# Score products of four strips in one step in a four-layer transformer kernel, with a new loading order and new engine orders

### What does this kernel compute?

```python
# layer 0: adaptive layernorm, 16 heads of 64, MLP of 512
mod = silu(c) @ W_mod + b_mod
x = x + g_msa * attention(modulate(layernorm(x)))        # softmax(q k^T / 8) v
x = x + g_mlp * (gelu(modulate(layernorm(x)) @ W1 + b1) @ W2 + b2)
# layer 1: rmsnorm with film, one head of 128, MLP of 512
x = x + softmax(Q K^T * 128**-0.5) V @ proj_w + proj_b
x = x + mlp(film(rmsnorm(x)))
# layer 2 (the third): adaptive layernorm, 16 heads of 8, MLP of 512
scores = einsum('bqhd,bkhd->bhqk', Q, K) / sqrt(8)
x = x + gate1 * (softmax(scores) V @ Wo + bo)
x = x + gate2 * mlp(...)
# layer 3 (the last): graph attention to the first 20 tokens, 16 heads of 8, two directions
aff = einsum('bnhd,bmhd->bnhm', qh, kh) / sqrt(8)
w = softmax(where(mask, aff, NEG) + label_bias)
out = einsum('bnhf,hgf->bnhg', einsum('bnhm,bmf->bnhf', w, kv), Wout) + bout
x = x + relu(self_feat + out[0] + out[1])
```

### What was edited?

- Layer 2's scores: one step S2 writes all four strips to four banks, where two steps wrote two strips each. The transposes have a step for each strip, and so have the exponentials.
- Layer 3's scores: TensorE writes all four strips in its first step (u3, k = 0); its second step does nothing. The other engines still work by pairs of strips.
- Filling transposes: 12, 2, 2 and 3 in place of 10, 1, none and 2. The first modulation product has 128 columns in place of 4.
- Loads: x of group 1 goes to the sync engine's queue, ahead of the first q and k weights; x of group 3 follows these and x of group 2 the first v weights.
- The order of steps on all four engines, and the dealing of banks, are new throughout.

```diff
-def back_steps(size):
+def back_steps():
     steps = norm_steps(4) + [Step("kq2", 0, ["k2", "q2"], ["k2", "q2"]), Step("v2", 0, ["v2"], ["v2"])]
-    for s in range(2 * size + 1):
-        for what, lag in (("S2", 0), ("T2", 1), ("T2'", 1), ("E2", 0)):
...
+    steps.append(Step("S2", 0, [("A", u) for u in range(S4)], [("A", 0)]))
+    for u in range(S4):
+        if u + 1 < S4:
+            steps.append(Step("E2", u, [], [("A", u + 1)]))
+        steps.append(Step("T2", u, [("T", u)], [("T", u)]))
+    steps.append(Step("V2", 0, ["a2_0"], ["a2_0"]))
...
     for k in range(5):
-        both = [("S3", 2 * k), ("S3", 2 * k + 1)] if k < 2 else [("T3", k - 2)] if k < 4 else ["a3"]
-        steps.append(Step("u3", k, (["vb"] if k == 0 else []) + both, (["vb"] if k == 0 else []) + both))
+        begins = ["vb"] + [("S3", u) for u in range(S4)] if k == 0 else [] if k == 1 else [("T3", k - 2)] if k < 4 else ["a3"]
+        ends = ["vb", ("S3", 0), ("S3", 1)] if k == 0 else [("S3", 2), ("S3", 3)] if k == 1 else begins
+        steps.append(Step("u3", k, begins, ends))
...
 ORDERS = {
     "PE": (
-        "AsCADAADADBAADDAADBDDDACBDADBDABADDAADDADDeABCADDDBDDAsCADADACBDBACDDeeDBCADsCADBDDBBAAACBDDCAACAeCs"
...
-        "VSSTLLUTSSTVUbUUbTVTTUUUTUbTVbVTUUVbTTTUUUTVTVUTVTUVTUUTfUTfcfUUcfUbUfUUcdbdcdcdbdffcfdcdcdbfcd"
+        "ACADBAeBACBeABBBACBABABACCBeCCBBBCBCBAACACBCAsACAABCBBBDCBCAeBACeCBBBACCACCDABBCBACCsABBBAsBDsDCCDBC"
...
+        "SMUSSSTTSMUSSMMVTTVTUSTVSUVbbUVTVUTTUbUVcVUcVbVVcVcVUVcUUUbVVVVddVdbVdVVVdVbcfffcffbdddcffbdfcf"
...
-        condT = sb("condT", [D, 2, 32])
+        condT = sb("condT", [D, 2, D])
...
+            load(w[1].x_res[:, 0:SIZES[1], :], group(t["x"], 1), x_in[1])
             load(w_qkv[:, 0:2, 0:2, :], w_qkv_in[:, 0:2, 0:2, :], qkv0_in)
+            load(w[3].x_res[:, 0:SIZES[3], :], group(t["x"], 3), x_in[3])
             load(w_qkv[:, 0:2, 2:3, :], w_qkv_in[:, 0:2, 2:3, :], v0_in)
-            for g in range(2, NG):
-                load(w[g].x_res[:, 0:SIZES[g], :], group(t["x"], g), x_in[g])
+            load(w[2].x_res[:, 0:SIZES[2], :], group(t["x"], 2), x_in[2])
...
-            act.dma_start(w[1].x_res[:, 0:SIZES[1], :], group(t["x"], 1)).then_inc(x_in[1], 16)
...
-                            fill(P.bank("q_0"), 2)
+                            fill(P.bank("q_0"), 3)
...
                     elif what == "S2":
-                        b = k // 2
-                        if k % 2 == 0:
-                            pe.wait_ge(*km_ready.nth(g, b))
-                        banks_free(P, drained=["q2"] if k == 0 else [], empty=[("A", u) for u in (2 * k, 2 * k + 1)])
+                        pe.wait_ge(*km_ready.nth(g, 0))
+                        banks_free(P, drained=["q2"], empty=[("A", u) for u in range(S4)])
                         for n in range(2):
-                            for u in (2 * k, 2 * k + 1):
+                            for u in range(S4):
...
-                        if k < 2:
-                            banks_free(P, drained=[f"q3_{d}" for d in range(2)] if k == 0 else [], empty=[("S3", u) for u in (2 * k, 2 * k + 1)])
+                            banks_free(P, drained=[f"q3_{d}" for d in range(2)], empty=[("S3", u) for u in range(S4)])
                             for d in range(2):
-                                for u in (2 * k, 2 * k + 1):
+                                for u in range(S4):
...
-            fill(ps[7], 10)
+            fill(ps[7], 12)
             pe.wait_ge(cond_in, 16)
             pe.transpose(ps[0][:, B:2 * B], cond_raw[:, :], ident[0:B, 0:B])
-            fill(ps[7], 1)
+            fill(ps[7], 2)
...
             pe.wait_ge(mod0_in, 16)
+            fill(ps[7], 2)
             pe.wait_ge(cond_ready, 1)
             for m in range(2):
-                ins = pe.matmul(ps[1][:, m * B:(m + 1) * B], w_mod[:, m, :], condT[:, 0, 0:B], start=True, stop=True)
+                ins = pe.matmul(ps[1][:, tok(m)], w_mod[:, m, :], condT[:, 0, :], start=True, stop=True)
```

More of the change, by code:

```diff
@@ L157 @@
 for _g in range(NG):
-    STEPS.update({FRONTS[_g]: front_steps(SIZES[_g]), MIDS[_g]: mid_steps(), BACKS[_g]: back_steps(SIZES[_g]), ENDS[_g]: end_steps()})
+    STEPS.update({FRONTS[_g]: front_steps(SIZES[_g]), MIDS[_g]: mid_steps(), BACKS[_g]: back_steps(), ENDS[_g]: end_steps()})
 ENGINES = ("PE", "DVE", "ACT", "POOL")
@@ L168 @@
     "PE": (
-        "AsCADAADADBAADDAADBDDDACBDADBDABADDAADDADDeABCADDDBDDAsCADADACBDBACDDeeDBCADsCADBDDBBAAACBDDCAACAeCs"
-        "DAACAACDCBBACMMMBBCBAMJeseeBJMBBJsBMMJJMMBJJCCJCBCCJCMeBBBJMCBBBCJMMJJMCCJCeJBCBCJCBMJMBMJCBJCCJBJCJ"
-        "MKMJKCMKJJKCLSSKKMKSMSLLSKMLLSMLKKLSKSMKLVVSVSLKLVSLVSKLVSLVKLVKVKKKLLVKLVSLKKLSVKSLVSLKKLTSVTSTLSTT"
-        "VSSTLLUTSSTVUbUUbTVTTUUUTUbTVbVTUUVbTTTUUUTVTVUTVTUVTUUTfUTfcfUUcfUbUfUUcdbdcdcdbdffcfdcdcdbfcd"
+        "ACADBAeBACBeABBBACBABABACCBeCBBBCBCBAACACBCAsACAABCBBBDCBCAeBACeCBBBACACCACDABBCBACCsABBBAsBDsDCCDBC"
@@ L173 @@
+        "AAACACDBCAAeBsDAsDBCCACCAACBADKDDADJKDKeeCJKJCeDJLKLKJDKDJJLKDJLDLKKDLLKDKLJJKJDKLDLDJJLDKKLJKJLLKDD"
+        "LJDLJKLDDKDKLJDKJKLDLDDKKTJJDTJLJDLTMJMTMJLMSMSTTSTLLSSUUTSTMMTSTUMUSMSUMMSSMMMMSUMTSMTMUMSMTMUUSUTU"
+        "SMUSSSTTSMUSSMMVTTVTUSTVSUVbbUVTVUTTUbUVcVUcVbVVcVcVUVcUUUbVVVVddVdbVdVVVdVbcfffcffbdddcffbdfcf"
     ),
     "DVE": (
-        "AsAsAsDADADCAABDDBADDDBADDAADDCABDDAAABADDDDBCDADDBDDAADCADDAADeBBABCCDCDDADAeCCABBBCDAeeADBeADDeAAC"
-        "CCsADeAAADMCBBMCBCMMABMAJsMJeCJBJsMBBJJMMBJCCMBBCJBJCCJBBMBCJCCCCMBJMMBBJMJMCJBJeBCJBBCCCJCJMBJCJBCK"
@@ L177 @@
-        "MMKJCKJMKJKJSCKLSMSLKLSMKMSKMLLSKLMVKLSSLVSLVKLLKVVKLVVLSSSKLSKVLKKKLKLVVSKVKLLSKSLVSLVKKTTLSTVSSLTS"
-        "VSTLTLUTSSUVbUTTUVUTTUbTUTbUVbTUUVVVTUUVTTUbVTTTTUUVTTUUfTfUbUfbUcUfcfUUUcdfdfcdcdcddcdbffcddcb"
+        "AAsBsABBCACABBACBBDABBCABACCBBBACBCBCBCBCAAAACABCACCBBDABeCCBABCsBBBBAAeADeACCCBCACABBBeACeCADDABCDs"
+        "ACCBDBAeCBACACCsDseBCAAAADBDKCeADKADDCJDKJCJCJKJKLKDeJDLDKJLLLLKKJJKDLDDKJDKLLKJKLDDKKJLDJLDJKLDDLJK"
+        "JLLKDJKDLDDKJDJLKDLDDJLKKKJTDLLTJJDMTMMJTJSTLLSTSLMMTSSUMTSUMMUMSSMMSMSMUMSTSSMTTUMUUMTTMUMMSMUUTUSM"
@@ L179 @@
+        "MSUSTSMSTTSSSUTMVTTSVUVSTTUVbUTbVUVUTbVUcUcVUVbUVVUVcbVcbcVUVbdVdVdVVcVVdVVdVcffdfdffffdbbcfdcf"
     ),
     "ACT": (
[L181 to L184, removed]
+        "AAABBBCBBAABCBCAAABBDCCBBBABCACBBBACCDCBDACCAAAsABCeBBCCAeCCBBABAeACCBCeABBAeBCBsCBABsACBeDACBeDCCBC"
@@ L185 @@
+        "DAsAABCACsADDBADCAACCDCeCADDCDCADBABAKCKJJDDKDsKKJLJJLKLJLLKKDKJKKDJDDKKDLLJLDLKJJLKJJJKLLDKKLLKJKDL"
+        "DJDJJLLDJLJLKJeDKDDDDLDKDJKKJTTDLLDTJTLMLMJSLMMSMMUMMTTSUSUSTTTSSUMTSMMSMMMSSMTMSTUSTUMSMUMTUMUUTMSU"
+        "MTMSMSUUSSMSVTSTUUVSUVTVTTVTSSUVUUVbbUVVVVVbTbVUTVUUVVVcccbUdVdVcbVVVcVVfdcbbfddcfcdddfffffdbcf"
     ),
     "POOL": (
-        "ADBADBDDBDDADAACADBADAAsADDADDDADCAAAADCCCDDDDBADAADABDCAeDDBABssCDeBBAADDDeCDDDABCAABDAeCeeDDDCDACA"
-        "BseAAMBBBMAAsCMAMMCBeBMACBACJJMJCBCMBBJJMBCMJJBCJCBBMBJCMMJBJCCCCCBMBJBBMBJCMJJCMMJJCCJBJJJJJBBCCCCJ"
@@ L189 @@
-        "BKMJCKKKMSSCLSLLKKMLSMLKSMKMSSLSLKKKMVVSLKLKVSVKLSLLSKSLVSVLVVVLVSKKLLKKKKLLKVSSVSeLVLKLLSSKKSTTTTSV"
-        "VSLLVUUSTTUUbTUVUUTUVTVVVUVTTTbUbTUVUTTUUTTUbVbTfUfTUTUUsUfTbfTbUUTTUcUdcfdcbdfccffdcddcbddccdf"
+        "ABABAAABBBABCCBCCCBBAABBBDBDDDAssAABDADBCCCCCADCAABCBBCCBADeCAeACBBBCCABACBBBCBCeBCAseAABBBBBsBeBCAC"
+        "CCACBACeAAABCAAACCeCCeDCACAKDAADKACJCssLKLJJLDJDLJKJKDLDKDDDKDKKDJLKeKLJDDJKLLKKKDLLLDDDJJJJKKJDDJKL"
+        "JLJLKDKJDDDDLKLKDJLLLKJDJLDKKJTDLMMTLMMJMJJTTSSSMMLTMSLUSMSTTMMTMUTSSMSMUUTMTTSUSMSMUUSMTTTTMUUUUSSS"
@@ L191 @@
+        "SMMUUMTMMMUVVVUTSTSSVVTVVUTVTTTUVSScUUUSVSVcbbUbVbcbVbcbbVUUUdVVVdVdVVVcVVVcdffcdcfcddffdbfdfff"
     ),
@@ L193 @@
 BANK_OF = (
[L194 to L197, removed]
+    "0234567104273561423057210365720364517604312706524736150247536402135746024106254120534670123465017234"
+    "5260514370265347126304716235701356027456132704567205634172031546723054716230475612035641720541360725"
+    "4136072541360241537602410254103273357432731732150746734763427134625371037461023570436152376150247361"
+    "5306135012365041650471650164235716042537160425371426503724165037241365720"
 )
@@ L706, in head_keys @@
                 def head_keys(b):
[L707 to L711, removed]
+                    pool.wait_ge(small_ready, 1)
                     kb = w[g].qk[:, 1, tok(b)].unsqueeze(1).to_broadcast([D, HS, D])
@@ L720, in back @@
                         head_keys(0)
-                    elif what == "S2" and k % 2 == 0 and k // 2 + 1 < P.n:
-                        head_keys(k // 2 + 1)
-                    elif what == "T2'" and k % 2 == 1:
-                        b = k // 2
+                    elif what == "T2" and k == S4 - 1:
+                        b = 0
                         pool.wait_ge(*rinv2_ready.nth(g, b))
@@ L861, in back @@
                     elif what == "S2":
-                        exps(2 * k)
+                        exps(0)
                     elif what == "E2":
-                        exps(2 * k + 1)
```

(34 more changed lines are left out.)

### What did one profiled run look like?

One profiled execution on the slowest core, in us unless ns is written; L12 is line 12 of the kernel. 1 busy time (PEld: TensorE's weight loads), 2 busy tenths in 40 slices (PEclk: granted clock), 3 DMA queues, 4 the chain that ended last, 5 costly groups with the idle time before them and its releaser, 6 DMA issues.

```text
span 168.5 us, 4314 instructions; the slowest of 8 cores (166.4 to 168.5 us)
## 1 busy us (share of the span) xinstructions
PE 154.6 (92%) x1416; PEld 130.0 (77%) x1416; DVE 128.2 (76%) x490; ACT 119.2 (71%) x442; POOL 65.4 (39%) x126
## 2 busy tenths in 40 slices
PE   5799999999999999999998987889899897996893
PEld 4599999879989988789886765678677786884571
DVE  0558776778989999877889687576878769899951
ACT  3606897999568689843389899759799987731642
POOL 1112523789417156423242421521411315437820
PEclk9999999999999999999999999999999999998555
DMA  2989996300000000000000000000000000000002
GB/s 60 240 240 315 227 283 212 120 0 4 0 4 2 2 2 4 0 4 0 0 0 2 4 2 0 4 0 4 0 0 0 4 2 2 4 0 0 0 4 62
DMA packets 6461, 7.63 MB, mean 45 GB/s; under 512 B 547, under 2 KB 5464, under 8 KB 6440
## 3 DMA queue, kind: packets, MB, share of 16 engines
q1 hardware_dynamic: 5952, 7.07, 14.8%
q10 hardware_dynamic: 488, 0.29, 0.8%
HBM read 7.09 MB, written 0.26 MB: 44 GB/s over the span
## 4 chain that ended last, share of the span: by engine, by line
PE 65%; DVE 15%; issue 6%; POOL 5%; ACT 5%; DMA 2%; SPq 0%; DVEq 0%; POOLq 0%
PE bank L936 9%; PE bank L988 6%; PE bank L950 6%; PE bank L980 5%; PE bank L1003 5%; PE bank L1014 4%; PE bank L997 4%; PE bank L914 4%; PE bank L920 3%; PE bank L1079 3%; PE bank L1071 3%; ACT space L850 2%; DMA cond_raw<-in_cond 2%; PE bank L1144 2%; PE bank L955 2%
## 5 line engine op out<-in xcount | busy, mean ns | idle before, releaser
L638 POOL TENSOR_TENSOR rstd<-veps,half 128x1 f32<-128x1 f32 x24 | 13.2, 551 | 44.2 <-DVE veps L1238 32.2
L686 POOL TENSOR_TENSOR space<-space,frinv 128x256 f32<-128x256 f32 x32 | 19.3, 613 | 17.5 <-DVE frinv L1278 17.3
L796 ACT ACTIVATE space<-bank,fnegmax 128x128 f32<-128x128 f32 x64 | 22.8, 380 | 2.5 <-DVE fnegmax L1273 2.2
L850 ACT ACTIVATE space<-bank,negmax 128x128 f32<-128x128 f32 x64 | 22.7, 397 | 0.3 <-DVE negmax L1381 0.2
L821 ACT ACTIVATE mhid<-bank,col 128x128 f32<-128x128 f32 x48 | 14.3, 368 | 7.0 <-PE bank L950 6.7
L936 PE MATMUL bank<-mhT,w_qkv 128*128 128x128 f32 x128 | 17.7, 288 | 0.2 <-DVE mhT L1251 0.2
L936 PEld LDWEIGHTS bank<-mhT,w_qkv 128*128 128x128 f32 x128 | 16.4, 203 | 0.9 <-DVE mhT L1251 0.6
L802 ACT ACTIVATE space<-bank 128x256 f32<-128x256 f32 x32 | 11.2, 393 | 6.3 <-PE bank L997 6.3
L850 ACT ACTIVATION_READ_ACCUMULATOR space<-bank,negmax 128x1 f32 x64 | 15.2, 238 | 0.0
L950 PE MATMUL bank<-mhT,w_up 128*128 128x128 f32 x96 | 14.4, 280 | 0.5 <-DVE mhT L1251 0.5
L1273 DVE TENSOR_REDUCE fnegmax<-bank 128x2 f32<-128x256 f32 x32 | 11.6, 416 | 3.6 <-PE bank L988 3.6
(11 more groups left out here) (181 smaller groups left out, 404.3 us busy)
## 6 DMA issues: line engine op xcount, KB each, us to landing
w_mod<-in_w_mod SPq DMA_DIRECT2D x1, 896.0 KB, 16.8
w_qkv<-in_w_qkv SPq DMA_DIRECT2D x1, 768.0 KB, 9.1
w_up<-in_w_up SPq DMA_DIRECT2D x1, 768.0 KB, 8.1
w_down<-in_w_down SPq DMA_DIRECT2D x1, 768.0 KB, 11.0
w_out<-in_L_cond_W_out SPq DMA_DIRECT2D x1, 512.0 KB, 14.3
w_l<-in_w_l SPq DMA_DIRECT2D x2, 256.0 KB, 8.6
w_raw<-in_w SPq DMA_DIRECT2D x1, 512.0 KB, 6.9
adj<-in_mask_BxSxSx_ik SPq DMA_DIRECT2D x1, 440.0 KB
```

Source lines behind the costliest of these rows:

```text
L638: pool.tensor_tensor(w[g].rstd[:, stat, 0:n], w[g].veps[:, stat, 0:n], half[:, 0:n], ALU.pow).then_inc(rstd_ready.of(g), 1)
L686: pool.tensor_tensor(p, p, wide(w[g].frinv[:, u, :], D), ALU.mult).then_inc(fnormed.of(g), 1)
L796: ins = act.activation(w[g].fprobs[:, u % NP, b, :], P.bank(("S", u))[:, tok(b)], ACT.Exp, bias=w[g].fnegmax[:, u, b:b + 1], accum_out=w[g ...
L850: ins = act.activation(w[g].probs[:, u % NP, i, :], P.bank(("A", u))[:, tok(i)], ACT.Exp, bias=w[g].negmax[:, u, i:i + 1], accum_out=w[g]. ...
```

### How long did it take before?

| what | before |
| --- | --- |
| median of 3 runs | 170.07 us (169.96 to 170.47) |
| the profiled execution | 170.23 us |
| its span, slowest core (core 5) | 168.5 us |
| spans of the eight cores | 166.4 to 168.5 us |
| mean granted TensorE clock, by core | 0.958 to 0.985 |
| TensorE (PE) busy | 154.6 us, 92% |
| VectorE (DVE) busy | 128.2 us, 76% |
| ScalarE (ACT) busy | 119.2 us, 71% |
| GpSimd (POOL) busy | 65.4 us, 39% |
| DMA | 7.63 MB |
| the chain that ended last | PE 65%, DVE 15%, issue 6%, POOL 5%, ACT 5%, DMA 2% |

### What was predicted before the run?

TensorE was taken to bound most of the stretch where the change acts, with the end a chain of latencies. 170.1 - 3.4 + 1 = 167.7, plus half a microsecond for orders, gave 168.2 us, between 165.6 and 170.8.

### Faster or slower?

Run time went up by 0.67%.

| what | before | after |
| --- | --- | --- |
| median | 170.01 us (169.55 to 170.47, 9 runs) | 170.78 us (170.69 to 171.78, 9 runs) |
| profiled execution, its span | 170.23 us, 168.5 us | 170.78 us, 169.0 us |
| spans of the eight cores | 166.4 to 168.5 us | 166.2 to 169.0 us |
| TensorE busy | 154.6 us | 151.8 us |
| VectorE, ScalarE, GpSimd busy | 128.2, 119.2, 65.4 us | 128.9, 120.1, 65.5 us |

The kernel became slower: the ratio after to before is 1.0067, with a 95% interval of 1.0048 to 1.0085. It is formed from the single runs and not from the two medians, which would give 1.0045. It was forecast 1% faster.

A forecast was written before the change was run, and what follows sets the result against it.

The forecast's parts named there:

- The step that failed: End of the kernel: TensorE busy 5.94 of the last 8.5 us at clock 0.50; less work there leaves this as it is.
- this way to the other side: TensorE, with less work between waits, loses its clock several microseconds sooner; tail grows to about 172 us; slower 0.23.
- new loading order and new orders: At the front, the loading order and every engine's orders: counted as zero, with a wide margin.
- The saved TensorE work: Third and last layers' score products: about 1.0 + 0.6 us for each of four batches, 6.4 us of TensorE work.
- What the overlap is worth on the path: Score products on the chain, third and last layers: half of 4.3 + 2.6 us, so 3.4 us gained.
- The waits for four empty banks: Merged score steps want four empty banks of eight at once and start later: 1 us taken back.
- orders that fit less well: Half a microsecond added to 167.7 us for orders that fit less well, giving 168.2 us.
- The fills of the change itself: Extra fills lie in waits for loads and earn nothing by themselves; clock already 1.00 in the first 10 us.

### Why was the prediction wrong?

- **The main cause: TensorE's clock falls early on some cores.** In the changed kernel TensorE waits twice for VectorE, 0.68 and 0.49 us on the slowest core, and stands idle 1.26 of the 4 us between 140 and 144 us. Then it ran at 0.50 of its clock until about 150 us, in a stretch in which it had no gap at all. Before the change this core was busy 3.65 of the same 4 us and kept 1.00 until 154 us, where little was left but the last batches' short products. Five of eight cores lost the clock before 150 us after the change, none before it. From the end of the first of these waits to the end of the span the three cores that kept the clock took 25.9 us and the five others 26.9 to 27.9 us. In all runs of the changed kernel cores at a mean clock of 0.957 or less span 169.0 us in the median and cores at 0.972 or more 166.3 us; the slowest of eight sets the time. With nine transposes that nobody reads put in for the last batch, nothing else changed, 87 of 88 cores kept 0.972 or more and the kernel took 169.36 us: 0.64% faster than the kernel before (ratio 0.9936, 0.9907 to 0.9964), where the change without them is 0.67% slower. So the early fall costs 1.3%, 2.2 us, and turns a small gain into a small loss.
- **The step that failed:** the prediction held that TensorE's clock is low only in the tail, a chain of waits, and that less work there leaves this as it is; so it put the change of the clock at nothing. It missed where the clock would fall: in front of dense work, some 10 us sooner. The prediction named this way to the other side itself, TensorE losing its clock sooner while batches still queue, at about 172 us; it measured 170.78 us. But it gave less work between the waits as the reason. With the overlap undone, and TensorE's scores 7.6 us longer, the same two waits stood there, and three of eight cores lost the clock behind them: the waits come with the rest of the change, whose new loading order and new orders the prediction had counted as zero. Which part of it opens them was not tried alone.
- **The saved TensorE work: right, and a little small.** Forecast 6.4 us, since four strips should take as long as two; measured 9.1 to 4.6 us in layer 2 and 5.6 to 3.2 us in the last layer, 6.9 us. The forecast had read the overlap from products of another kind, 128 rows by 32 columns side by side; it held for strips of 32 rows too. The Trainium skill, "TensorEngine Tiling (Array Packing)", section "Key Properties", says that different tiles can execute in parallel; the trace agrees, with 16 instructions in 1.15 us where 8 took 1.13 us.
- **What the overlap is worth on the path was too low.** Forecast 3.4 us, half of the chain's share before. With the pairs of strips held apart by one full transpose the changed kernel took 179.07 us, 6.9 us more by the ratios, and 5.9 us more on cores with a high clock (166.3 to 172.2 us). Here the share that the scores had in one chain was not the limit of what their overlap gives.
- **What the rest of the change costs was too low as well.** The waits for four empty banks were put at 1 us, orders that fit less well at 0.5 us and all else at zero. The changed kernel without the overlap is 4.7% slower than the kernel before, 8 us, and a part of this is the clock: on cores with a high clock it is 172.2 against 167.4 us, so new orders, four banks at once, loads and fills together (and the eight transposes between the pairs) cost about 4.8 us. How these divide was not measured. With four strips per step in layer 2 alone and the old orders the kernel took 175.82 us, 3.0% more than before, with TensorE waiting 1.4 us at one such step for a bank and 3.1 us in all ahead of the four, where it had waited 0.0 us before. In the new orders it waits 1.7 us ahead of the four, but the chain then goes through ScalarE's exponentials, 9.9 us of its last 89 where it was 4.2 us of 88.5.
- **The net without the clock:** cores with a high clock went from 167.4 us before to 166.3 us after, 5.9 us gained and 4.8 us lost. That is the gain the change has when its clock holds, about 1 us, and not the 1.9 us forecast: two misses of 2.5 and 3.3 us that nearly cancel, which is luck. The two figures are from different sessions (in another one such cores of the kernel before had 167.2 us), but the kernel with nine transposes more was measured beside the kernel before and gives the same, 0.64% or 1.1 us.
- **The fills of the change itself** were said to earn nothing, since the clock is 1.00 in the first 10 us; it is 1.00 there after too. No run tried them, or the load order, alone.

### What carries over to other kernels?

A change of the step and the orders can move TensorE's short waits, and here two of them, 0.68 and 0.49 us and close together, stood ahead of a fall of its clock to half: read the granted clock in steps of 2 us on every core, not its mean on one, and compare where it falls with how much work still queues there. Where it falls in front of dense work, a handful of idle transposes near that place is worth more than fills in every wait: nine gave 1.3%, 60 gave nothing. And a step that needs four banks at once is another step for the schedule than two that need two each. It has to be measured together with the orders made for it: the merged step of layer 2 in the old orders was 3.0% slower than the kernel before, and the new orders without the overlap 4.7% slower.

### What did the runs show of the hardware that was not expected?

- Products of four 32-row strips overlap in whatever order they are issued, as long as nothing else stands between them: by all four in turn 1.15 us for sixteen instructions, by pairs 1.16 us. One full 128-row transpose between the pairs ends it: 1.13 us for each pair of strips, and 9.1 us for all 64 instructions in place of 4.6 us. The Trainium skill, "TensorEngine Tiling (Array Packing)", section "Key Properties", says that changing the tiling mode drains TensorE; the trace agrees.
- The same program on eight cores, with the same two waits on each, splits into three cores that keep the clock and five that lose it between 141.3 and 143.7 us, in the same execution. From the end of the first wait to the end of the span that is 25.9 us against 26.9 to 27.9 us. The whole spans don't split as cleanly (166.2 to 167.8 us against 167.2 to 169.0 us), since the cores reach the wait up to 2.5 us apart. What decides on which core the clock falls is not shown.
- The clock came back by itself while TensorE worked without a gap: on four of the five cores after about 7 us at 0.50, on the fifth after about half of that.
